# One program instead of two blocks: four expert tiles are opened while the last row tiles are routed

### What is the reference?

```python
x = x + adj @ (layernorm(x) * W)
xn = layernorm(x)
scores = xn @ Wg + bg
top, idx = top_k(scores, 2)
weights = softmax(top)
h = relu(xn @ W1[e] + b1[e])          # for the chosen experts e
x = x + sum(weights * (h @ W2[e] + b2[e]))
```

### What does the change do?

Both blocks become one program with no barrier between them. After row tile 20 has been counted, VectorE works out in small parts, between the groups of row tiles 23 and 24, which expert tiles are already full, and writes the first four (`EARLY`) into the tables. The loads of expert tiles 0 and 1 are issued during row tile 25. Routing of row tiles 24 and 25 is placed between the steps of expert tiles 0 and 1; the full tables follow on VectorE in tile 1. The eight pads are all issued by SyncE after tile 3's load, and only tile 4 and later ones wait for them. The 26 transposes that stood ahead of the expert stage are gone, `mark` moves from group 1 to group 0, and the turned `b1` is made in row tile 1.

```diff
+EARLY = 4
+EARLY_ROW = 20
...
                 body(r, True)
-            with eng.Fori(E + 1, PAIRS - 1) as r:
+            with eng.Fori(E + 1, PAIRS - 2) as r:
                 body(r, False)
+            body(PAIRS - 2, False)
             body(PAIRS - 1, False)
...
-        b2t = pool_f[:, 5632:5632 + 2 * D].rearrange("p (s d) -> p s d", s=2)
         pool_t = adj_in[:, :, :].rearrange("p a b -> p (a b)")
+        b2t = pool_t[:, 2048:2048 + 2 * D].rearrange("p (s d) -> p s d", s=2)
         yrow = pool_t[:, 0:2 * NH * D].rearrange("p (s h d) -> p s h d", s=2, h=NH)
         h32 = pool_t[:, 3584:3584 + KB * 2 * S].rearrange("p (a c n) -> p a c n", a=KB, c=2)
-        xT = pool_t[:, 2560:3584].bitcast(f16).rearrange("p (s v k n) -> p s v k n", s=2, v=2, k=KD)
+        xT = pool_t[:, 1024:2048].bitcast(f16).rearrange("p (s v k n) -> p s v k n", s=2, v=2, k=KD)
         pool_w = wst[:, :, :].rearrange("p a b -> p (a b)")
         cmp_n = pool_w[:, 0:E * NT].rearrange("p (e k) -> p e k", e=E)
         cmp_t = pool_w[:, 512:512 + TILES * E].rearrange("p (t e) -> p t e", e=E)
@@ -256,10 +259,14 @@
         e_raw, start_t, base_f = (pool_w[:, 1536 + 64 * i:1536 + 64 * i + TILES] for i in range(3))
         h_ps = [tp[a // 2][:, 512 * (a % 2):512 * (a % 2) + 512].rearrange("p (c n) -> p c n", c=2)
                 for a in range(KB)]
-        xT_ps = small[:, :].rearrange("p (k n) -> p k n", k=KD)
-        b1_ps = acc[0][:, 0, 0:E * KH]
+        b1_ps = small[:, 0:E * KH]
...
-            for t in range(4):
+            for t in range(EARLY):
                 body(t, t % 2, t // 2, sure)
+            if ready:
+                ready()
+            eng.wait_ge(tables_rdy, 1)
...
+                def all_there():
+                    sp.wait_ge(pads_known, 1)
+                    pad(sp, range(E))
+                    sp.wait_ge(pad_st, 16 * E)
+                    for s in range(2):
+                        sp.wait_ge(sent[s], 32 * PAIRS)
+                store_x1(NT - 2, 0)
+                sp.wait_ge(early_rdy, 1)
+                sp.wait_ge(tposed, NG * (NT - 1))
                 for s in range(2):
-                    store_x1(NT - 2 + s, s)
-                sp.wait_ge(pads_known, 1)
-                pad(sp, range(0, E // 2))
+                    sp.wait_ge(sent[s], 32 * ((EARLY_ROW + 2 - s) // 2))
+                for t in range(2):
+                    load_rows_of(t, t)
+                store_x1(NT - 1, 1)
+                tiles(sp, tile, all_there)
...
+                            if isinstance(i, int) and i == 1 and g == 1:
+                                act.wait_ge(b1_done, 1)
+                                nc.scalar.activation(b1t[:, :], b1_ps, ACT.Copy, scale=S_H).then_inc(b1_rdy, 1)
...
                 pairs(act, body)
                 root(NT - 1, 1)
                 split_row(NT - 1, 1, PAIRS - 1)
+                exps(0, 0, 0)
+                hidden_hi(0, 0)
                 gate_in(NT - 1)
-                act.wait_ge(pads_known, 1)
-                pad(act, range(E // 2, E))
+                tiles(act, tile)
...
+                def tile(t, s, q, have):
+                    if isinstance(t, int) and t == 1:
+                        dispatch(NT - 1, 1)
+                        pool.wait_ge(spare_st, 16 * (TILES - LEAST + 1))
+                        for n in range(2):
+                            pool.wait_ge(x1_st[n], 16 * PAIRS)
+                    if there(t - 1):
+                        with have(t - 1) as u:
+                            scatter(u, 1 - s)
+                    with have(t + 1) as u:
+                        gate_weights(u, 1 - s, q + s)
+                rest_of_row(NT - 1, 1)
+                gate_weights(0, 0, 0)
                 dispatch(NT - 2, 0)
-                rest_of_row(NT - 1, 1)
-                dispatch(NT - 1, 1)
-                pool.wait_ge(spare_st, 16 * (TILES - LEAST + 1))
-                for s in range(2):
-                    pool.wait_ge(sent[s], 16 * NT)
+                tiles(pool, tile)
...
+            def early_tables(dve, part):
+                first_t = iota_t[:, 0:EARLY]
+                if part == 0:
+                    dve.wait_ge(tstep, steps[0])
+                    dve.wait_ge(early_seen, 1)
+                    step(dve, nc.vector.tensor_tensor(
+                        cmp_n[:, :, 0:KT], over(early_total, (P, E, KT), "p (e z) -> p e z"),
+                        over(thr_full, (P, E, KT), "p (z k) -> p z k"), ALU.is_ge))
+                    step(dve, nc.vector.tensor_reduce(full, cmp_n[:, :, 0:KT], axis=AX.X, op=ALU.add))
+                elif part == 1:
+                    step(dve, nc.vector.tensor_tensor_scan(cum_full, one_e[:, :], full, 0.0, ALU.mult, ALU.add))
+                    step(dve, nc.vector.tensor_tensor(
+                        cmp_early, over(first_t, (P, EARLY, E), "p (t z) -> p t z"),
+                        over(cum_full, (P, EARLY, E), "p (z e) -> p z e"), ALU.is_ge))
+                elif part == 2:
+                    step(dve, nc.vector.tensor_reduce(e_f[:, 0:EARLY], cmp_early, axis=AX.X, op=ALU.add))
+                    step(dve, nc.vector.tensor_tensor(
+                        cmp_early, cmp_early, over(full, (P, EARLY, E), "p (z e) -> p z e"), ALU.mult))
+                elif part == 3:
+                    step(dve, nc.vector.tensor_reduce(start_early, cmp_early, axis=AX.X, op=ALU.add))
+                    step(dve, nc.vector.tensor_tensor(start_early, first_t, start_early, ALU.subtract))
+                elif part == 4:
+                    step(dve, nc.vector.tensor_scalar(base_early, e_f[:, 0:EARLY], float(CAP), None, ALU.mult))
+                    step(dve, nc.vector.scalar_tensor_tensor(base_i[:, 0:EARLY], start_early, float(S), base_early,
+                                                             ALU.mult, ALU.add))
+                elif part == 5:
+                    step(dve, nc.vector.tensor_copy(e_i[:, 0:EARLY], e_f[:, 0:EARLY]))
+                    step(dve, nc.vector.tensor_tensor(left, full, cum_full, ALU.subtract))
+                elif part == 6:
+                    step(dve, nc.vector.tensor_scalar(left, left, float(EARLY), 0.0, ALU.add, ALU.max))
+                    nc.vector.tensor_tensor(taken[:, 0:E], left, full, ALU.min).then_inc(early_rdy, 1)
...
                                 choose(i - 2, s, r - 1)
-                            if g == 1 and not second:
                                 mark(i - 2, s)
...
+                            if isinstance(i, int) and i == EARLY_ROW + 2 and g == 5:
+                                slot_constants(dve)
+                            if isinstance(i, int) and i == EARLY_ROW + 3 and g == 2:
+                                dve.wait_ge(early_done, 1)
+                                nc.vector.tensor_tensor(early_total, next_ps, region[:, :], ALU.subtract) \
+                                    .then_inc(early_seen, 1)
+                            if isinstance(i, int) and NG * i + g >= NG * (EARLY_ROW + 3) + 3:
+                                early_tables(dve, NG * i + g - NG * (EARLY_ROW + 3) - 3)
...
+                def tile(t, s, q, have):
+                    if there(t - 1):
+                        with have(t - 1) as u:
+                            result(u, 1 - s, q + s - 1)
+                    if isinstance(t, int) and t == 1:
+                        positions(NT - 1, 1)
+                        dve.wait_ge(total_done, 1)
+                        nc.vector.tensor_copy(padat[:, :], next_ps).then_inc(pads_known, 1)
+                        nc.vector.tensor_tensor(total[:, :], next_ps, region[:, :], ALU.subtract) \
+                            .then_inc(tstep, 1)
+                        steps[0] += 1
+                        slot_tables(dve)
+                    with have(t) as u:
+                        weights(u, s)
+                    with have(t + 1) as u:
+                        hidden(u, 1 - s)
+                        which(u, 1 - s)
+                    if isinstance(t, int) and t == 0:
+                        choose(NT - 1, 1, PAIRS - 1)
+                        mark(NT - 1, 1)
                 pairs(dve, body)
                 choose(NT - 2, 0, PAIRS - 1)
                 mark(NT - 2, 0)
                 residual(NT - 1, 1, PAIRS - 1)
                 statistics(NT - 1, 1)
                 normalise(NT - 1, 1, PAIRS - 1)
+                dve.wait_ge(b1_rdy, 1)
+                dve.wait_ge(early_rdy, 1)
+                hidden(0, 0)
+                which(0, 0)
                 positions(NT - 2, 0)
-                slot_constants(dve)
-                choose(NT - 1, 1, PAIRS - 1)
-                mark(NT - 1, 1)
-                positions(NT - 1, 1)
-                dve.wait_ge(total_done, 1)
-                nc.vector.tensor_copy(padat[:, :], next_ps).then_inc(pads_known, 1)
-                nc.vector.tensor_tensor(total[:, :], next_ps, region[:, :], ALU.subtract).then_inc(tstep, 1)
-                steps[0] += 1
```

(211 more changed lines are left out.)

280 lines of the change are left out of this document (62 added, 218 removed).

### What does the profiler show before the change?

The page is one execution under the profiler, slowest core; times in us unless marked ns, Lnnn a source line. Parts: engine busy times, 40 slices in busy tenths (PEclk is TensorE's granted clock), DMA queues, the critical chain, the costliest instruction groups (busy, mean ns, idle before and its releaser), DMA issues. The chain is left out here.

```text
span 694.8 us, 18906 instructions
## 1 busy us (share of the span) xinstructions
PE 634.1 (91%) x5340; PEld 523.8 (75%) x5341; DVE 476.9 (69%) x1243; ACT 307.0 (44%) x563; POOL 288.7 (42%) x301
## 2 busy tenths in 40 slices
PE   1797999999999999999809989999999999999992
PEld 1687998989989899999708757777777777776771
DVE  5766788787887866575644775776777667676772
ACT  4736676666667634334203333333333333333331
POOL 3755564655556431312220334344344434443343
PEclk9999999999999999999958999999999999999997
DMA  8578787787877764655143444344344434445442
GB/s 285 172 251 289 243 293 260 258 287 248 298 246 278 251 224 163 202 184 144 39 154 47 73 63 69 63 61 69 60 61 75 71 59 61 76 67 66 61 61 30
DMA packets 84204, 103.54 MB, mean 149 GB/s; under 512 B 46093, under 2 KB 76363, under 8 KB 80843
## 3 DMA queue, kind: packets, MB, share of 16 engines
q1 hardware_dynamic: 71834, 84.72, 40.4%
q0 software_dynamic: 12064, 17.18, 13.9%
q10 hardware_dynamic: 272, 1.20, 0.7%
HBM read 74.36 MB, written 22.71 MB: 140 GB/s over the span
## 5 line engine op out<-in xcount | busy, mean ns | idle before, releaser
L823 PE MATMUL acc<-hid,adjT 128*128 128x256 f16 x2028 | 249.5, 274 | 0.0
L823 PEld LDWEIGHTS acc<-hid,adjT 128*128 128x128 f16 x2028 | 198.2, 99 | 22.1
L1120 PE MATMUL tp<-adj_in,w1s 128*128 128x256 f16 (+1 forms) x1488 | 161.8, 266 | 3.0 <-issue 3.0
L1120 PEld LDWEIGHTS tp<-adj_in,w1s 128*128 x1488 | 138.5, 98 | 25.6 <-issue 4.8
L688 DVE SCALAR_TENSOR_TENSOR adjT<-tp,adjT 128x640 f16<-128x640 f32 (+1 forms) x156 | 113.8, 730 | 62.2 <-ACT adjT L428 61.5
L1135 PE MATMUL acc<-w2s,hid 128*128 x456 | 149.9, 379 | 1.7 <-issue 1.7
L1002 POOL DMA_INDIRECT out_dram<-adj_in,zi x62 | 98.7, 1592 | 110.0 <-issue 81.4
L428 ACT ACTIVATE adjT<-tp 128x640 f16<-128x640 f32 (+1 forms) x156 | 97.8, 627 | 65.4 <-PE tp L808 65.0
L1031 DVE SCALAR_TENSOR_TENSOR adj_in<-tp,b1t 128x512 f32<-128x512 f32 x124 | 83.8, 689 | 60.2 <-PE tp L1120 54.5
L1137 PE MATMUL acc<-w2s,hid 128*128 x456 | 124.3, 273 | 0.0
L808 PE MATMUL tp<-ident,adj_in 128*128 128x128 f32 x676 | 102.2, 278 | 23.1 <-DMA adj_in<-in_adj_dram 13.3
(11 more groups left out here) (124 smaller groups left out, 470.9 us busy)
## 6 DMA issues: line engine op xcount, KB each, us to landing
adj_in<-in_adj_dram SPq DMA_DIRECT2D x24, 1663.5 KB, 8.9
wst<-in_L_ffn_W_dram SPq DMA_DIRECT2D x32, 512.0 KB, 4.0
hid<-in_L_ffn_b_dram SPq DMA_DIRECT2D x31, 128.0 KB, 3.5
out_dram<-xin SPq DMA_DIRECT2D x26, 128.0 KB, 2.6
xin<-in_x_dram SPq DMA_DIRECT2D x25, 128.0 KB
x_rows<-w1s POOLq DMA_DIRECT2D x7, 260.0 KB, 5.5
adj_in<-in_adj_dram SPq DMA_DIRECT2D x1, 1455.6 KB, 8.2
x_rows<-x_rows ACTq DMA_DIRECT2D x4, 260.0 KB, 4.9
```

The lines of the kernel that those rows point to most:

```text
L823: last = nc.tensor.matmul(acc[s][:, 0, :], adjT[:, g % NBUF, av, b * P:(b + 1) * P], hid[:, blk, hv, :], start=(blk == 0 and n == 0), stop ...
L1120: last = nc.tensor.matmul(h_ps[c // 2][:, c % 2, slots], w, xT[:, s, xv, k, slots], start=(k == 0 and n == 0), stop=(k == KD - 1 and n == 2))
```

### How fast was the old version?

| what | value |
|---|---|
| time, median of 3 runs (lowest to highest) | 694.87 us (694.48 to 696.02) |
| time of the profiled execution | 696.52 us |
| its span | 694.8 us |
| PE busy over the span | 634.1 us (91%) |
| DVE busy over the span | 476.9 us (69%) |
| bias or low part of the hidden layer on DVE, mean of one (eight in a tile) | 689 and 682 ns |
| expert stage: first matmul of a tile | 371.00 us |
| PE busy from 680.00 us to the end at 694.8 us | 2.55 us |

### Faster or slower?

The edit saved 3.7% of the run time.

| | kernel before | kernel after |
|---|---|---|
| median (lowest to highest) | 694.67 us (694.42 to 696.02), 4 runs | 669.35 us (666.91 to 669.69), 4 runs |
| profiled execution's own time / span | 696.52 / 694.8 us | 669.69 / 667.9 us |

The kernel after takes 0.9626 of the time of the kernel before (95% interval 0.9607 to 0.9644), 25.3 us less.

A forecast was written before the change was run, and what follows sets the result against it. The prediction took TensorE to bound both stages: 27.8 - 4 - 1.2 - 1 = 21.6 us gained, so 673.3 us, plus 0.9 us for tile 4's load or expert changes: 674.2 us, range 670 to 680 us.

The forecast's parts named there:

- the row stage, put at 1 us longer: Row stage, to the end of its last product: forecast to change by +1.0 us.
- the losses in the expert stage, put at 6.1 us: Expert stage, from its first matmul to the end of the span: forecast to change by +6.1 us.
- TensorE is the limit in both stages, so that the 27.8 us between them are the prize: Between last row product and first expert matmul: a serial chain of 27.80 us that the change takes off the path.
- The loads of the first two tiles are there in time: At the seam: early tables are ready before row tile 25, so `up` of tile 0 follows the last product at once.
- The 4.5 us that the forecast gave a load: Transposing loads ahead of the first `up`: said to need 4.5 us, from 366.44 to 370.9 us.
- TensorE waits 4 us in tile 0 for VectorE: In `rank` and `passed`: TensorE waits 4 us for VectorE's result of tile 0 and positions, due about 363.3 us.
- The end of `down` of tile 0, 359.3 us: Expert stage: `up` of tiles 0 and 1 runs to 353.7 us, then `down` of tile 0 ends near 359.3 us.
- The routing matmuls between the tiles cost 1.2 us: Expert stage: routing's own matmuls, now placed between expert tiles, cost TensorE 1.2 us.
- 0.9 us for a late load of tile 4 or for extra changes of expert: Expert stage: 0.9 us added for part of tile 4's load or extra expert changes in the order of tiles.
- the sum behind the gap: Expert stage after the seam: the forecast's losses there, +6.1 us in all.
- Early tables and the merged mark cost the row stage 1 us: Row stage: early tables and merged mark on VectorE cost about 1 us, VectorE being busy 8.39 of 13.10 us there.

### Why was the prediction right in its main mechanism and 4.9 us too high?

The main cause of the measured 25.3 us, 694.67 to 669.35 us, is that the routing, pads and load between the stages no longer stand ahead of the first expert matmul. Between the last product of the rows and the first matmul of the experts lay 27.9 us; now the two overlap by 0.2 us. With one program but the old order (routing, pads, full tables, then the first loads) 22.9 us of it were there again and the kernel took 689.49 us; with only the routing put ahead, 8.2 us of it and 675.99 us; the kernel before took 696.1 us beside them. So 8.2 us of the 27.9 us were the routing and 14.7 us the pads and the load, with the tables beside them. The last 5.0 us went with the block boundary: about 3.8 us the barrier (9.4 us from the end of the pads' issue to the first load, 5.6 us without it) and about 1.2 us the 26 filler transposes that TensorE still ran when the load had, by an estimate, landed.

Two steps of the forecast failed: the row stage, put at 1 us longer, became 2.0 us shorter, and the losses in the expert stage, put at 6.1 us, were 3.2 us net. The forecast in turn:

- *TensorE is the limit in both stages, so that the 27.8 us between them are the prize.* Right: the gap went from 27.9 us to nothing. But TensorE does have a gap inside the expert stage of the kernel before, 2.40 us, and it comes into the last but one point.
- *The loads of the first two tiles are there in time.* Right: the first goes out at 333.6 us, `up` starts at 340.9 us without waiting. The 4.5 us that the forecast gave a load, 366.44 to 370.9 us, were not its length: before, the 26 transposes ended last there, and with them left out `up` started 3.3 us after the issue. Nothing hung on it.
- *TensorE waits 4 us in tile 0 for VectorE.* The place was right: TensorE stands idle for 1.54 us for the positions and 1.32 us more before the next `up`. The waits are 2.9 us, and the granted clock falls behind them, so that this `up` takes 7.08 us in place of 5.40 us: 4.5 us in all. The number 4 came from a wait alone, reckoned too late: VectorE's work on tile 1 was put behind the end of `up`, to 16 us after the last product, but starts as the first parts of `up` land and ends 14.9 us after it (355.96 against 341.10 us), and choose and mark then take 1.5 us, not the 2.4 us that they took in the serial chain. The clock wasn't in the forecast at all. Two misses that cancel, so the 4 came out near by luck. The end of `down` of tile 0, 359.3 us, doesn't follow from the terms given for it either (353.7 + 10.05 - 5.3 is 358.45 us); it came out close, 16.4 us after the last product against 16.2 us.
- *The routing matmuls between the tiles cost 1.2 us.* They cost 0.8 us by the starts of the lines.
- *0.9 us for a late load of tile 4 or for extra changes of expert.* None of it: `up` of the fifth tile starts with no idle time, 7.3 us after its load was issued. The other way round, a loss of the kernel before went away, which the sum had put at nothing. Before, the fourth tile is a half one (its `up` takes 3.68 us), and ahead of the second `up` behind it TensorE stood idle for 2.40 us and lost 1.68 us more to the clock, 4.1 us together:

```profile
406.05 1.27 SPq L918 DMA_TRANSPOSE adj_in<-x_rows  x1
...
417.11 7.08 PE L1120 MATMUL tp<-adj_in,w1s 128*128 128x256 f16 x48 [2.40 <-issue]
```

  It wasn't the load of that tile, which had been issued 11.1 us earlier, and the profile names nothing that TensorE waited for. What it was stays open. With four whole tiles in front, the half one is the sixth, its `up` takes 4.53 us and the idle time at the same place behind it is 0.3 us. In all four traces with the new order of tiles it is 0.3 us (with the routing put ahead there was another wait, 1.86 us ahead of the fifth tile, for a load), in both with the old order it is long (2.40 and 2.14 us, the second with no loss of clock). So the expert stage lost 3.2 us where the sum had 6.1 us. This step, the sum behind the gap, is one of the two that failed. The profiled execution of the kernel before was 1.85 us above its median, so a part of the 4.1 us may belong to that execution.
- *Early tables and the merged mark cost the row stage 1 us.* This is the other step that failed, and in its sign. The row stage became 2.0 us shorter. The move of `mark` took it out from beside GpSimd's subtraction of weight tiles: a comparison of 16 elements a partition took 1.68 us on average before, ending with GpSimd's instruction, and 0.175 us after. `mark` moved alone in the kernel before gave 690.35 us against 696.1 us (ratio 0.9932, 0.9907 to 0.9957), with 3.0 us of the difference in the rate of matmuls in the row stage; put back in the kernel after, the row stage ended 2.8 us later and the kernel took 671.73 us. The early tables cost TensorE nothing that shows: from 300 to 330 us TensorE starts 284 matmuls after and 283 before, with VectorE busy 20.7 us and 17.9 us.

The busy share of VectorE, 69%, isn't its load. Some 32 us of it were waiting: `hot` (the comparison) and `pos` (a row's place) took 25.2 us and 11.8 us between 75 and 250 us, for 29 operations that take 4.8 us in all when nothing holds them. VectorE's busy time over the span fell by 32.3 us with the change, and by 32.4 us, with the same 1243 instructions, with `mark` moved alone. The row of `hot` with 128x16 elements and 1.8 us was in the trace of before and should have been asked about.

What stays open: the rest of the change costs the row stage 0.75 us by one pair (343.86 us with `mark` put back, 343.11 us before) and 2.2 us by the other (341.10 us after, 338.93 us with `mark` moved alone). Which of the two is nearer isn't shown: near 54 us TensorE waits 1.87 us before, 0.81 us with `mark` moved alone, and not at all in the kernels of one program. In all four traces of one program TensorE waits 2.6 to 2.8 us for an adjacency load near 60 us and has a granted clock of 0.96 from 37 to 75 us; in the two of two blocks it waits 1.7 us and has 1.00. Why that load lands later wasn't tried. Of the 3.2 us in the expert stage 0.7 us are not placed. And the time with `mark` moved alone fell by 5.8 us, of which the row stage explains 3.0 us.

### What carries over to other kernels?

Where two stages are joined by a serial chain of small steps, don't shorten the chain: find work of the next stage that the data so far already settle, and run it over the chain; then look for the first place where the busy engine must wait for the routing after all, as its price is the wait and the slower clock behind it. Read the duration of small VectorE operations against their size before reading its busy share as load: one that takes far longer than elsewhere and ends together with a GpSimd instruction is waiting, and moving it by one group can be worth microseconds over the rows. And count matmuls per window, since a PE shown busy all the time may still start fewer of them.

### What did the runs show of the hardware?

- A VectorE operation with two SBUF inputs is held until a running GpSimd subtraction ends: `hot`, 0.17 us alone, took 1.80 us beside one of 2.13 us and up to 1.94 us in the trace. Operations with a PSUM input ran beside it at their usual 0.42 us.
- Short idle stretches can cost more than themselves, but don't always. The kernel before stood idle for 2.40 us and then ran an `up` under a granted clock of 0.76 on average; with `mark` moved alone it stood idle for 2.14 us at the same place and the clock stayed at 1.00:

```profile
414.71:417.11 2.40, 0.00 (x1) 0.01 (x1) 1.83 (x6) 1.05 (x3) 0.00 (x0) 1.00 0.16 32
417.11:424.19 7.08, 7.08 (x49) 5.64 (x50) 2.46 (x4) 1.67 (x4) 3.75 (x4) 0.76 0.64 88
```

```profile
410.40:412.60 2.20, 0.06 (x2) 0.01 (x1) 2.04 (x8) 0.80 (x2) 0.17 (x1) 1.00 0.00 0
412.60:418.00 5.40, 5.40 (x49) 4.79 (x50) 2.45 (x4) 1.92 (x5) 3.17 (x2) 1.00 0.92 103
```

  A mean of 0.76 is a stretch at the lower of two levels and then the higher one. The Trainium skill, "TensorE: Matmul & The Clock Gate", section "What's actually happening", names them, 1.2 and 2.4 GHz, and says that recent activity of TensorE sets which is granted; the rows agree, in that the clock fell behind idle time.
- The 26 transposes that stood ahead of the expert stage seem to have kept the clock up: behind them the first two `up` took 10.64 us (10.79 us with `mark` moved alone), without them, after a gap, 12.5 us (old order) and 12.9 us (routing first). They also held the first `up` back, by an estimate 1.2 us before. No run took them out alone.
- A transposing load of 256 rows from HBM let its matmul start 3.3 us after it was issued (361.57 to 364.91 us); with a boundary between two blocks 9.4 us lay between the end of the pads' issue and the first load, without it 5.6 us.
